# One-core language-model tower: normalisation arithmetic and expert preparation placed elsewhere, and another order of the last iteration

## The edit

The expert indices are computed by VectorE in the prologue, from a load with a semaphore of its own. The additions on the experts move from steps 10 to 18 of iteration 0 to steps 0 to 6 of iteration 1, and the waits for them from step 0 of iteration 1 to step 8 (the DMA queue) and step 9 (TensorE). Mean and variance are scaled by VectorE behind its reductions, no longer by GpSimd, which keeps the centring, the power and the final product, with a semaphore in place of its drains. The multiplications of `gate` are left out. In the last iteration the order on TensorE puts both last values first, and the layernorm of quarters 0 to 3 of sequence 7 subtracts the mean in one wide operation issued before the wait for the power and multiplies in two wide ones, where eight operations of one tile each stood behind that wait.

```diff
-F_LAST = [(0, 0, "x2T", 0), (0, 0, "x2T", 1), (0, 1, "in", 0), (0, 1, "in", 1), (1, 0, "mlp0", 0), (1, 1, "mlp0", 1),
-          (2, 0, "attn", 3), (2, 1, "x2T", 2), (3, 0, "mlp1", 0), (3, 0, "in", 2), (3, 1, "mlp1", 1), (3, 1, "mlp0", 2),
-          (4, 0, "out", 0), (4, 1, "out", 1), (5, 0, "x2T", 3), (5, 1, "mlp1", 2), (6, 0, "in", 3), (7, 0, "mlp0", 3),
-          (7, 1, "out", 2), (8, 0, "mlp1", 3), (9, 0, "out", 3)]
+F_LAST = [(1, 1, "x2T", 0), (1, 1, "x2T", 1), (2, 0, "attn", 3), (2, 0, "in", 0), (2, 0, "in", 1), (2, 1, "mlp0", 0),
+          (2, 1, "mlp0", 1), (3, 0, "x2T", 2), (3, 0, "mlp1", 0), (3, 1, "in", 2), (3, 1, "mlp1", 1), (4, 0, "x2T", 3),
+          (4, 0, "mlp0", 2), (4, 1, "in", 3), (5, 0, "out", 0), (5, 0, "mlp1", 2), (5, 1, "mlp0", 3), (6, 0, "out", 1),
+          (7, 0, "mlp1", 3), (7, 1, "out", 2), (8, 0, "out", 3)]
...
-                sp.dma_start(route_i[:, :], route).then_inc(load2, 16)
+                sp.dma_start(route_i[:, :], route).then_inc(route_in, 16)
...
-                if s == 0 and is_it(b, 1):
+                if s == 8 and is_it(b, 1):
                     sp.wait_ge(ready, 4)
...
             def centre(n, src):
-                p, st = nc.gpsimd, stat[n]
-                p.tensor_tensor(st[:, 1, :], st[:, 0, :], lnc[:, 0:1].broadcast_to([P, TILES]), ALU.mult)
-                p.drain()
-                p.tensor_tensor(xn[n][:, :, :], src, st[:, 1, :].unsqueeze(2).broadcast_to([P, TILES, D]),
+                nc.gpsimd.tensor_tensor(xn[n][:, :, :], src, stat[n][:, 1, :].unsqueeze(2).broadcast_to([P, TILES, D]),
                                 ALU.subtract).then_inc(ln_xc[n], 1)
 
             def deviation(n, tiles):
-                p, st = nc.gpsimd, stat[n]
-                for row, op in ((2, ALU.mult), (3, ALU.add), (4, ALU.pow)):
-                    if row > 2:
-                        p.drain()
-                    ins = p.tensor_tensor(st[:, row + 1, tiles], st[:, row, tiles],
-                                          lnc[:, row - 2:row - 1].broadcast_to([P, tiles.stop - tiles.start]), op)
-                return ins
+                st = stat[n]
+                return nc.gpsimd.tensor_tensor(st[:, 5, tiles], st[:, 4, tiles],
+                                               lnc[:, 0:1].broadcast_to([P, tiles.stop - tiles.start]), ALU.pow)
...
                 if nb:
-                    nc.gpsimd.drain()
+                    pool.wait_ge(ln_rstd[0], nb - 1)
...
                 if s == 1 and looks:
                     pool.wait_ge(hres_in, 16 * (b + 1))
-                    nc.gpsimd.tensor_tensor(gate[:, :], gate[:, :], gate[:, :], ALU.mult)
...
-                if s == 0 and is_it(b, 1):
+                if s == 9 and is_it(b, 1):
                     pe.wait_ge(ready, 4)
...
                 for n in range(2):
                     v.memset(O[n][:, :, :], 0.0).then_inc(out_dma[n], 16)
+                expert_rows()
+
+            def expert_rows():
+                v = nc.vector
+                dve.wait_ge(route_in, 16)
+                v.tensor_copy(route_f[:, 0], route_i[:, :])
+                v.drain()
...
+                v.tensor_scalar(route_e[:, :], route_f[:, 0], float(N_EXPERTS), None, ALU.add)
...
             def sums(n, which, src):
-                nc.vector.tensor_reduce(stat[n][:, 2 * which, :], src, AX.X, ALU.add).then_inc(
-                    (ln_sum if which == 0 else ln_var)[n], 1)
+                v, st = nc.vector, stat[n]
+                v.tensor_reduce(st[:, 2 * which, :], src, AX.X, ALU.add)
+                v.drain()
+                if which == 0:
+                    v.tensor_scalar(st[:, 1, :], st[:, 0, :], 1.0 / D, None, ALU.mult).then_inc(ln_sum[n], 1)
+                else:
+                    v.tensor_scalar(st[:, 4, :], st[:, 2, :], 1.0 / D, EPS, ALU.mult, ALU.add).then_inc(ln_var[n], 1)
...
             def last_norm(c, q, part):
...
                     v.tensor_scalar(st[:, 4, some], mean_var[:, some, 1], EPS, None, ALU.add).then_inc(last_var, 1)
+                    v.tensor_tensor(xn[1][:, some, :], H1[q][:, some, :], mean_var[:, some, 0:1].broadcast_to(wide),
+                                    ALU.subtract)
                 else:
+                    v.drain()
                     dve.wait_ge(last_rstd, c + 1)
...
-                    for t in tiles:
-                        v.tensor_scalar(X2s[:, t, 0:D], H1[q][:, t, :], mean_var[:, t, 0:1], st[:, 5, t:t + 1],
-                                        ALU.subtract, ALU.mult)
-                    for t in tiles:
-                        v.tensor_scalar(xn[1][:, t, :], H1[q][:, t, :], mean_var[:, t, 0:1], st[:, 5, t:t + 1],
-                                        ALU.subtract, ALU.mult)
+                    factor = st[:, 5, some].unsqueeze(2).broadcast_to(wide)
+                    v.tensor_tensor(X2s[:, some, 0:D], xn[1][:, some, :], factor, ALU.mult)
+                    v.tensor_tensor(xn[0][:, some, :], xn[1][:, some, :], factor, ALU.mult)
                     v.drain()
-                    v.tensor_tensor(X2s[:, some, D:P], xn[1][:, some, :], X2s[:, some, 0:D].bitcast(F32),
+                    v.tensor_tensor(X2s[:, some, D:P], xn[0][:, some, :], X2s[:, some, 0:D].bitcast(F32),
                                     ALU.subtract).then_inc(last_x, 1)
...
-                if is_it(b, 0) and s >= 10:
-                    mlp_weights(s - 10)
+                if is_it(b, 1) and s < 7:
+                    for part in ((0, 1), (2,), (3,), (4,), (5,), (6,), (7, 8))[s]:
+                        mlp_weights(part)
```

More of the change, by code:

```diff
@@ L170, in tower_kernel @@
         rows_all = sb("rows_all", [P, P], I32)
-        gate = sb("gate", [P, 1])
-        lnc = sb("lnc", [P, 3])
+        lnc = sb("lnc", [P, 1])
         G = [sb(f"G{n}", [P, TILES, D]) for n in range(2)]
@@ L220, in tower_kernel @@
         load2 = sem("load2")
+        route_in = sem("route_in")
         ready = sem("ready")
@@ L236, in tower_kernel @@
         ln_sq = [sem(f"ln_sq{n}") for n in range(2)]
+        ln_rstd = [sem(f"ln_rstd{n}") for n in range(2)]
         ln_x = [sem(f"ln_x{n}") for n in range(2)]
@@ L469, in prologue @@
             def prologue():
-                nc.gpsimd.memset(gate[:, :], 0.0)
-                for n, x in enumerate((1.0 / D, EPS, -0.5)):
-                    nc.gpsimd.memset(lnc[:, n:n + 1], x)
+                nc.gpsimd.memset(lnc[:, :], -0.5)
                 nc.gpsimd.drain()
                 pool.wait_ge(rows_ready, 1)
-                nc.gpsimd.tensor_tensor(gate[:, :], gate[:, :], gate[:, :], ALU.mult)
                 for t in range(10):
@@ L502, in first_deviation @@
                 pool.wait_ge(first_var, 4 * nb + c + 1)
-                nc.gpsimd.tensor_tensor(st[:, 5, tiles], st[:, 4, tiles], lnc[:, 2:3].broadcast_to([P, TPB]),
+                nc.gpsimd.tensor_tensor(st[:, 5, tiles], st[:, 4, tiles], lnc[:, 0:1].broadcast_to([P, TPB]),
                                         ALU.pow).then_inc(first_rstd, 1)
             def centre(n, src):
-                p, st = nc.gpsimd, stat[n]
-                p.tensor_tensor(st[:, 1, :], st[:, 0, :], lnc[:, 0:1].broadcast_to([P, TILES]), ALU.mult)
-                p.drain()
-                p.tensor_tensor(xn[n][:, :, :], src, st[:, 1, :].unsqueeze(2).broadcast_to([P, TILES, D]),
+                nc.gpsimd.tensor_tensor(xn[n][:, :, :], src, stat[n][:, 1, :].unsqueeze(2).broadcast_to([P, TILES, D]),
                                 ALU.subtract).then_inc(ln_xc[n], 1)
             def deviation(n, tiles):
-                p, st = nc.gpsimd, stat[n]
-                for row, op in ((2, ALU.mult), (3, ALU.add), (4, ALU.pow)):
-                    if row > 2:
-                        p.drain()
-                    ins = p.tensor_tensor(st[:, row + 1, tiles], st[:, row, tiles],
-                                          lnc[:, row - 2:row - 1].broadcast_to([P, tiles.stop - tiles.start]), op)
-                return ins
+                st = stat[n]
+                return nc.gpsimd.tensor_tensor(st[:, 5, tiles], st[:, 4, tiles],
+                                               lnc[:, 0:1].broadcast_to([P, tiles.stop - tiles.start]), ALU.pow)
             def normalise(n, dst):
@@ L573, in step @@
                     pool.wait_ge(ln_var[0], nb - 1)
-                    deviation(0, slice(0, TILES))
+                    deviation(0, slice(0, TILES)).then_inc(ln_rstd[0], 1)
                 for (k, c, nb) in t_events(b, s):
@@ L587, in step @@
                     pool.wait_ge(ln_var[1], b)
-                    deviation(1, slice(0, TILES))
-                    nc.gpsimd.drain()
+                    deviation(1, slice(0, TILES)).then_inc(ln_rstd[1], 1)
+                    pool.wait_ge(ln_rstd[1], b)
                     normalise(1, xn[1][:, :, :])
@@ L909, in prologue @@
                     v.memset(O[n][:, :, :], 0.0).then_inc(out_dma[n], 16)
+                expert_rows()
[4 more added lines that the diff above has]
+                v.drain()
```

(30 more changed lines are left out.)

## What the kernel has to compute

```python
h = table[:, 192:256][ids]                       # gather of 64 columns, [8, 2048, 64]
xn = (h - mean(h)) / sqrt(var(h) + 1e-5)         # layernorm without weights
c_q, c_kv = xn @ Wq_comp, xn @ Wkv_comp
q = [c_q @ Wqc, rope(c_q @ Wqr)]; k = [c_kv @ Wkc, rope(c_kv @ Wkr)]; v = c_kv @ Wv
h = h + softmax(causal(q k^T / 8)) @ v
x2 = layernorm(h).reshape(-1, 64)
route = repeat(route_id, 256)                    # 64 groups of 256 tokens, 16 experts
y = relu(x2 @ Wi.T + bi)
for l in range(2):
    y = relu(y @ Ws[l].T + bs[l] + (y @ Wr[l, e].T + br[l, e] for e == route) + y)
h = h + (y @ Wo.T + bo)
```

## Where the time went without the edit

| what | value |
|---|---|
| median of 3 runs | 657.59 us |
| profiled execution, its own time / its span | 657.48 / 655.6 us |
| TensorE matmul busy | 598.1 us (91%) |
| VectorE busy | 361.0 us (55%) |
| ScalarE busy | 332.4 us (51%) |
| GpSimd busy | 327.8 us (50%) |
| chain that ended last: TensorE / VectorE / issue / GpSimd | 83% / 7% / 5% / 2% |
| TensorE busy between 124 and 200 us | 74.80 of 76 us |
| first transposes of the last iteration (quarters 0 and 1) begin | 630.55 us |
| last values (chunk 19 of sequence 7) begin | 635.09 us |
| last output add begins | 652.75 us |

### Profiler output for the unedited kernel

One profiled execution on the slowest core, in us unless ns is written; L12 is line 12 of the kernel. 1 busy time (PEld: TensorE's weight loads), 2 busy tenths in 40 slices (PEclk: granted clock), 3 DMA queues, 4 the chain that ended last, 5 costly groups with the idle time before them and its releaser, 6 DMA issues.

```text
span 655.6 us, 9349 instructions
## 1 busy us (share of the span) xinstructions
PE 598.1 (91%) x2926; PEld 377.7 (58%) x2926; DVE 361.0 (55%) x860; ACT 332.4 (51%) x537; POOL 327.8 (50%) x418
## 2 busy tenths in 40 slices
PE   0467888799999999999999999999999999999996
PEld 0354444455766566655666566665666576655564
DVE  4587667675356625564356635574456634575323
ACT  5223334245654565455664565455654565356454
POOL 5776453558526872568526863568524520043011
PEclk9998899799999999999999999999999999999999
DMA  7553555004530335205530345105520244000211
GB/s 85 68 133 83 138 103 131 10 9 110 148 75 18 67 93 148 47 8 135 135 69 13 74 111 140 31 9 140 139 60 9 65 123 120 18 16 26 72 50 32
DMA packets 52723, 50.17 MB, mean 77 GB/s; under 512 B 26115, under 2 KB 37187, under 8 KB 52675
## 3 DMA queue, kind: packets, MB, share of 16 engines
q1 hardware_dynamic: 48578, 45.37, 25.0%
q0 software_dynamic: 4096, 4.20, 7.4%
HBM read 7.47 MB, written 4.19 MB: 18 GB/s over the span
## 4 chain that ended last, share of the span: by engine, by line
PE 83%; DVE 7%; issue 5%; POOL 2%; ACT 2%; DVEq 1%; DMA 0%; POOLq 0%; ACTq 0%
PE Y L737 20%; PE S L718 11%; PE S L719 9%; PE F L834 8%; PE M L792 8%; PE S L792 5%; PE T L763 5%; PE F L839 4%; PE F L812 4%; PE T L768 2%; PE F L820 2%; POOL G L494 1%; DVE pm L1023 1%; PE F L823 1%; DVE M L1020 1%
## 5 line engine op out<-in xcount | busy, mean ns | idle before, releaser
L636 ACT ACTIVATE prob<-S 128x1024 f32<-128x1024 f32 (+2 forms) x160 | 143.2, 895 | 144.7 <-PE S L719 142.9
L737 PE MATMUL Y<-prob,X 128*64 128x512 f32 (+3 forms) x640 | 160.9, 559 | 0.0
L494 POOL DMA_INDIRECT G<-in_table,rows_all x128 | 126.2, 986 | 29.4 <-issue 24.8
L718 PE MATMUL S<-Q,K 128*128 128x512 f32 (+1 forms) x320 | 129.2, 408 | 12.7 <-issue 7.5
L719 PE MATMUL S<-Q,K 128*128 128x512 f32 (+1 forms) x320 | 116.8, 369 | 0.0
L1023 DVE TENSOR_REDUCE pm<-M 128x1 f32<-128x512 f32 x88 | 60.7, 689 | 65.6 <-PE M L792 65.2
L1023 DVE TENSOR_REDUCE pm<-S 128x1 f32<-128x512 f32 x104 | 70.4, 687 | 40.3 <-PE S L792 40.0
L718 PEld LDWEIGHTS S<-Q,K 128*128 128x128 f32 x320 | 60.9, 190 | 35.4 <-issue 22.2
L792 PEld LDWEIGHTS M<-K,Q 128*128 128x128 f32 x145 | 27.7, 191 | 85.1 <-issue 41.1
L792 PE MATMUL M<-K,Q 128*128 128x512 f32 (+2 forms) x145 | 68.7, 474 | 0.3 <-DVE pm L1023 0.3
L623 ACT ACTIVATE hid<-F,wexp 128x256 f32<-128x256 f32 x112 | 47.0, 470 | 39.7 <-PE F L834 39.5
(11 more groups left out here) (145 smaller groups left out, 833.1 us busy)
## 6 DMA issues: line engine op xcount, KB each, us to landing
K<-QKh SPq DMA_DIRECT2D x64, 128.0 KB
Q<-QKh SPq DMA_DIRECT2D x64, 128.0 KB
wexp<-experts SPq DMA_DIRECT2D x60, 129.0 KB, 2.3
K<-QKl SPq DMA_DIRECT2D x32, 128.0 KB
Q<-QKl SPq DMA_DIRECT2D x32, 128.0 KB
H<-G SPq DMA_DIRECT2D x8, 512.0 KB, 3.2
out<-O SPq DMA_DIRECT2D x32, 128.0 KB, 2.0
G<-in_table,rows_all POOLq DMA_INDIRECT x128, 3.4
```

Of the source, the lines that this page charges most:

```text
L494: nc.gpsimd.indirect_dma_start(out=G[nb % 2][:, t, :], out_offset=None, in_=table_rows, in_offset=bass.IndirectOffsetOnAxis(ap=rows_all[:, ...
L636: nc.scalar.activation(prob[s % PBUF][:, first:end], S[s % 2][:, first:end], ACT.Exp).then_inc(p_ready, 1)
L718: nc.tensor.matmul(dst, K1[par][:, ks], Q1[par][:, qs], start=True, stop=False)
L737: ins = nc.tensor.matmul(Y[D * half:D * half + D, q0:q0 + w], X[par][:, part[0], :], prob[s % PBUF][:, col:col + w], start=first and not ( ...
```

## Expected

The prediction took TensorE to bound the kernel except at the ends of the pipeline, and priced only those: 657.6 - 6.0 (seam) - 2.2 (tail) = 649.4 us, range 646.0 to 653.5.

## Timing with the edit

New time over old: 0.9915, so faster.

| what | before | after |
|---|---|---|
| median | 657.44 us (4 runs, 655.83 to 657.72) | 651.86 us (4 runs, 651.55 to 652.11) |
| ratio, 95% interval | | 0.9915 [0.9893, 0.9937] |
| profiled execution, its own time / span | 657.48 / 655.6 us | 652.11 / 650.3 us |
| last exponential of sequence 7 begins | 627.49 us | 625.93 us |
| last output add begins | 652.75 us | 647.50 us |

The change made the kernel 5.6 us faster, inside the predicted range and 2.5 us short of the likeliest case. The executions of the kernel before differ among themselves together with TensorE's mean granted clock: of 36 later executions the four at 0.986 took 659.46 to 661.51 us, those at 0.993 and 0.994 took 655.21 to 657.21 us, and the profiled one has 0.988; the four of the kernel after all have 0.994. The ratio is that of the times, after to before, each kernel against the kernel before of its own session.

The account below looks back on a forecast made before the run.

Parts of the forecast that it names:

- the seam between iterations 0 and 1: TensorE's gap there closes: 4 us of gap, 2.4 us of half clock and 1 us before it saved; net minus 6.0 us.
- the tail: End of the kernel: output projection 3.2 us earlier, wide layernorm 1.2 us more, half of 4.4 us given back; net minus 2.2 us.
- The extra microsecond: Steps before the seam in iteration 0, rid of their additions, save 1 us more.
- The additions in iteration 1: Additions of about 0.7 us each fall where VectorE is busy 12.81 us of 18; 1.4 us charged for late reductions.
- The rest runs beside a busy TensorE, and I give it nothing: Everywhere except the ends of the pipeline, work runs beside a busy TensorE, so the change there is worth nothing.
- Half of these 4.4 us is given back: In the tail, other quarters' products now stand between the fourth's on TensorE and return half of the 4.4 us gain.
- The strongest way to a slower kernel: Drain did not hold the centring, seam keeps gap and low clock, additions hold iteration 1, tail gains 2: 661 us; slower 0.03.

## Review

### Why the prediction was right about the range, and where its terms missed

The forecast was 649.4 us (646.0 to 653.5) from 657.6: 6.0 us from the seam between iterations 0 and 1, 2.2 us from the tail, nothing elsewhere. Measured were 651.86 us, 5.6 us less than before, ratio 0.9915 [0.9893, 0.9937]. Direction, both places and the mechanism at the seam were right; four terms were mis-sized, and the split between the two places was wrong. That the range was met is in part luck: the head of the kernel gave a third of what it should, and the tail 1.5 us more than it should.

**Main cause of the outcome: the new order of the last iteration.** With the edits of the tail alone the kernel took 652.06 us (ratio 0.9918 [0.9889, 0.9947]), with the whole change 651.86. By the starts of the same exponentials (ScalarE does 20 for each sequence, counted here from 0) and of the last output add in the traces, the tail gave 3.7 us in both kernels. A second hole of TensorE, at the seam, was closed too and gave 6.2 us in the traces, but 4.3 were given back behind it through work put on VectorE ahead of the reductions that free score banks: 2.3 in iteration 1 and 2.0 from there to the end of iteration 7. So 1.9 us were left of a forecast of 6.0, and the times of the two kernels do not show even these.

**The seam: the mechanism was right, the gross size 1.2 us too large (7.4 forecast, 6.2 measured).** The prediction said that the routing arithmetic and the wait of GpSimd behind its drain (an instruction that lets the engine go on only when its own earlier work is done) both held the last reductions, and that TensorE therefore stood still 4 us and then ran 4.8 us at half clock. TensorE's idle time fell from 4.46 to 1.01 us, and the stretch behind it has a clock of 1.00 instead of 0.50. Each half of the change alone does little: with only the expert work moved the kernel took 658.89 us (ratio 1.0013 [0.9993, 1.0032]), as VectorE then waited 3.11 us for the squares; with only the normalising changed it took 655.65 us (ratio 0.9972 [0.9953, 0.9992]) and the gap stayed at 2.77 us with a clock of 0.68. About 0.9 of the 6.2 us belongs to the execution in which the kernel before was profiled: in the trace with the tail's edits alone, whose seam is unchanged, the gap is 4.48 us, the clock behind it 0.64, and the seam 0.9 us shorter. The extra microsecond that I credited to the steps of iteration 0 without their additions was hardly there: between exponentials 8 and 17 of that iteration the lead over the kernel before did not change (+0.34 and +0.37 us), and at exponential 18 it had grown by 0.4, which the 6.2 us already hold.

**The additions in iteration 1: charged 1.4 us, the iteration lost 2.3.** The failed step is that I priced them by VectorE's mean load in a stretch of 18 us. What counts is what stands behind each. Eight additions were laid on seven steps; the last two, 1.50 us together, fell between the sum of squares and the reduction that frees a score bank, and TensorE waited 1.59 us. With one of the two a step and the other two steps later the kernel took 650.06 us and that wait was 0.17. Of the 2.3 us the two additions are 1.4, and 0.25 are the drain and the scaling of the next paragraph.

**"The rest runs beside a busy TensorE, and I give it nothing": wrong by 2.0 us.** GpSimd's relief is off the path, but the same edit puts a drain and a scaling of 0.17 us on VectorE behind each sum of squares, right ahead of the reduction of a score bank, and there TensorE has no slack. It lost 0.23 to 0.26 us at that step in each of iterations 2 to 7, 1.5 us in all. With the scaling of the squares back on GpSimd the step loses at most 0.03 us. That kernel still took 654.53 us, because a drain of GpSimd again held other work at the seam, so this cost was a fair price for the larger gain. The largest single piece of the rest, 0.4 us between exponentials 3 and 4 of iteration 3, stands where VectorE's add of the attention output took 2.06 us beside a product of GpSimd instead of 0.42, and TensorE then waited 0.25 us for a reduction. No run takes this collision away by itself, so its price is read from the traces and not shown; the scaling of the mean stands at the same place.

**The tail: predicted 2.2 us, measured 3.7.** Relative to the last exponential the output projection of the fourth quarter came 3.9 us earlier (I had 3.2). From there to its transposes took 7.14 us instead of 7.79, a gain of 0.65 where I had 1.2: VectorE's part from the end of the power to the end of the layernorm fell from 2.8 to 1.8 us, though one wide multiplication took 0.95 us beside an addition of GpSimd and not 0.42, but TensorE then came to the transposes 0.46 us after it, from another product. From the transposes to the last add took 9.10 us instead of 8.29, so 0.8 were given back, not 2.2. "Half of these 4.4 us is given back" is the step that failed: it treats the other quarters' products as additional work in the chain, but the chain leaves TensorE idle while ScalarE evicts. Before, TensorE was busy 6.30 us of the last 11.20, after the change 8.81 of the last 11.90; most of the products filled waits. With the old eight-operation layernorm in the changed kernel it took 651.62 us, not to be told from 651.86; its trace puts the wide form at 0.3 us. Nearly all of the tail's gain is thus the order on TensorE.

**The strongest way to a slower kernel** assumed that the drain did not hold the centring. It did: the centring began 4.09 us after the end of the small product ahead of it with the drain, and at 112.83 instead of 117.11 without it. Why the drain holds GpSimd 4.09 us at that place, and 1.05 at the same point of iterations 1 to 5, no run settles.

The 1.87 us of one routing operation on 64 numbers was a price of its surroundings. It began 0.08 us after GpSimd's centring of 1.90 us and ended with it; where GpSimd did not work beside it the same operation took 0.18 us. The Trainium skill, SBUF — State Buffer, section "Who interferes with whom", describes this as a shared pair of ports that a VectorE scalar operation in a two-port mode and a GpSimd operation cannot hold at once, the later one being fully blocked. By that rule the operation cannot end before GpSimd's does, and the trace agrees (119.06 and 119.01 us).

### What to carry to other kernels

A hole between two pipelined stages can have two causes that end within a microsecond or two of each other; look for what the engine would wait for next once the first is gone, and count the low clock behind the hole. Here it went only when the hole was nearly closed, and it differed between two traces with the same hole, so compare a place with a second trace of the same code before believing a microsecond of it. Price an operation moved onto a half-idle engine by the instruction that stands behind it and who waits for that one, not by the engine's busy share: 0.25 us before a bank is freed cost 0.25 us in every iteration, while additions of 0.7 us each one and two steps further on cost nothing that shows. In a serial tail, independent products between the links of the chain are cheap while the matrix engine waits for evictions: 2.5 us more of them cost 0.8 us here.

### What the runs showed of the hardware

- The first drain of GpSimd behind the gathers of iteration 0 held it 4.09 us in the kernel before, in the two partial kernels that kept it (the tail alone, the expert work alone), and at the next drain in line where the first had been taken away; at the same point of iterations 1 to 5 it held it 1.05 us in the kernel before.
- The power -0.5 on GpSimd is the dear part of the small operations: 2.93 us for 128x16, beside 0.22 us for a product of the same size. The kernel after therefore lowers GpSimd's busy time only from 327.8 to 317.6 us.
- TensorE's granted clock in the 4.8 to 4.9 us behind its idle time at the seam: 0.50 after 4.46 and 3.96 us, 0.68 after 2.77 us, 1.00 after 1.01 us. With only the tail changed it was 0.64 after 4.48 us, so the length of the gap alone does not settle it.
- With GpSimd's 1.88 us product running beside it, VectorE's final add of the attention output took 1.77 us; the same operation elsewhere takes 0.42 us. In the kernel before this occurs in iterations 1 and 6 (1.71 us), in the kernel after in each of iterations 1 to 6 (1.77 us, once 2.06). The rows are those of iteration 1 after the change:

```profile
124.44 1.88 POOL L518 TENSOR_TENSOR X<-xn,stat 128x1008 f32<-128x1008 f32 x1 [0.39 <-PE Y L727]
124.83 1.77 DVE L1096 TENSOR_TENSOR H<-att,H 128x256 f32<-128x256 f32 x1
128.48 0.42 DVE L1096 TENSOR_TENSOR H<-att,H 128x256 f32<-128x256 f32 x1
```
